# Attention with queries and keys as two fp32r parts in place of three bf16 ones, and two heads in the two halves of TensorE's rows

## What was changed

Queries and keys are split into two fp32r parts instead of three bf16 parts, so the middle step is gone, and for the first block of rows GpSimd makes the low part itself. The three products high x high, high x low and low x high take 48 rows, with two more rows for the parts of the maximum. Two such stacks lie in rows 0 to 63 and 64 to 127 of QT and KT: heads 0 and 1 of a group in the lower half, heads 2 and 3 in the upper. The scores for the maxima are issued as a matmul in one half of the rows and one in the other, into two banks; no fp32r matmul is narrower than 256 columns. The maxima of query tiles 4 to 7 are taken over two chunks of keys and combined. The constant rows of -1 are now 32 rows of each half, written by GpSimd after the weights are split. The positions of the maxima in the list of events come from a formula, and the second scores alternate between the halves. A few buffers of later stages have other addresses.

```diff
-PARTS = 3
+PARTS = 2
...
-STACK = 6 * HEAD_DIM
+STACK = 3 * HEAD_DIM
 ROWS = STACK + MAX_PARTS
+ROW_TILE = 64
+ROW_TILES = P // ROW_TILE
+PER_TILE = REP // ROW_TILES
+
+
+def tile_rows(n, first, last):
+
+    return slice(ROW_TILE * n + first, ROW_TILE * n + last)
...
-                    for part, ready in enumerate((staged_h, staged_m, staged_l)):
-                        sp.wait_ge(ready, item + 1)
+                    for part in range(PARTS):
+                        if part == 0:
+                            sp.wait_ge(staged_h, item + 1)
+                        elif item < LAST:
+                            sp.wait_ge(staged_l, item + 1)
+                        else:
+                            sp.wait_ge(last_staged_l, item - LAST + 1)
                         store_part(sp, item, part, staged, Q_dram, K_dram, early_stored, late_stored)
...
+                pool.wait_ge(w_split, NT)
+                for n in range(ROW_TILES):
+                    pool.wait_ge(v_set, 2 + n)
+                    nc.gpsimd.memset(KT[tile_rows(n, ROW_TILE // 2, ROW_TILE), :, :].bitcast(F32), -1.0).then_inc(v_set, 1)
+                pool.wait_ge(v_set, 4)
+                for n in range(BLOCKS - 1):
                     for i in range(PAIRS):
                         t = products[i]
                         if n < BLOCKS - 1:
@@ -298,8 +304,8 @@
                                                         ).then_inc(rotated, 1)
                         for item in items(n, i):
                             pool.wait_ge(staged_h, item + 1)
-                            nc.gpsimd.tensor_tensor(rotated_tile(item), rotated_tile(item), stage(item, 0), ALU.subtract
-                                                    ).then_inc(rest, 1)
+                            nc.gpsimd.tensor_tensor(stage(item, 1), rotated_tile(item), stage(item, 0), ALU.subtract
+                                                    ).then_inc(staged_l, 1)
...
-                def middle(item):
-                    act.wait_ge(rest, item + 1)
-                    nc.scalar.copy(stage(item, 1), rotated_tile(item)).then_inc(staged_m, 1)
...
                 def low(item):
-                    dve.wait_ge(staged_m, item + 1)
-                    dve.tensor_tensor(stage(item, 2), rotated_tile(item), stage(item, 1), ALU.subtract
-                                      ).then_inc(staged_l, 1)
+                    if item < LAST:
+                        return
+                    dve.wait_ge(staged_h, item + 1)
+                    dve.tensor_tensor(stage(item, 1), rotated_tile(item), stage(item, 0), ALU.subtract
+                                      ).then_inc(last_staged_l, 1)
...
-    for part, count in ((0, 3), (1, 2), (2, 1)):
-        rows = slice(HEAD_DIM * at, HEAD_DIM * (at + count))
+    for part, count in ((0, 2), (1, 1)):
         key = K_dram[g, HEAD_DIM * part:HEAD_DIM * (part + 1), cols]
-        sp.dma_start(KT[rows, slot, cols], key.unsqueeze(0).broadcast_to([count, HEAD_DIM, cols.stop - cols.start])
-                     ).then_inc(k_in, 16)
-        query = Q_dram[REP * g:REP * (g + 1), 0:HEAD_DIM * count, cols]
-        sp.dma_start(QT[rows, slot, :, cols], query.rearrange("h r n -> r h n")).then_inc(q_in, 16)
+        for n in range(ROW_TILES):
+            rows = tile_rows(n, HEAD_DIM * at, HEAD_DIM * (at + count))
+            sp.dma_start(KT[rows, slot, cols].bitcast(F32), key.unsqueeze(0).broadcast_to([count, HEAD_DIM, cols.stop - cols.start])
+                         ).then_inc(k_in, 16)
+            first = REP * g + PER_TILE * n
+            query = Q_dram[first:first + PER_TILE, 0:HEAD_DIM * count, cols]
+            sp.dma_start(QT[rows, slot, :, cols].bitcast(F32), query.rearrange("h r n -> r h n")).then_inc(q_in, 16)
...
-        SLOTS = [(0, (0, 1, 2, 3), P), (1, (0, 1, 2, 3), 2 * P), (2, (0, 1), 512), (2, (2, 3), 512),
-                 (3, (0, 1), 512), (3, (2, 3), 512)] + [(q, (j,), 1024) for q in range(4, 8) for j in range(REP)]
+        def chunk(q, c):
+
+            n = min((q + 1) * P - c * BLOCK, BLOCK)
+            return [(q, c, n, None)] if n <= 2 * P else [(q, c, n, h) for h in range(PER_TILE)]
+
+        SLOTS = [one for q in range(TILES) for c in range(1 + q // HALF) for one in chunk(q, c)]
...
-        STEPS = 4
+        STEPS = 3
+        HEAD_AT = (0, 2, 1, 3)
+        ONE_WIDE = 2 * P
...
-        MAX_AT = (-11.5, -11.47, -10.96, -10.58, -9.9, -9.73, -8.92, -8.69, -8.57, -8.25, -7.99, -7.62, -7.28, -6.96,
-                  -6.54, -6.14, -5.58, -5.16, -5.04, -4.23, -3.97, -3.12)
+        widths = [(4 if h is None else 2) * n + 70 for _, _, n, h in SLOTS]
+        MAX_AT = [-11.5 + NU * w / (sum(widths) + 600) for w in itertools.accumulate([0] + widths[:-1])]
...
+        def queries(g, j, q, count, last):
+
+            n, h = divmod(j, PER_TILE)
+            return QT[tile_rows(n, 0, last), g % KEPT, h, q * P:(q + count) * P]
+
+        def keys(g, j, a, b, last):
+            return KT[tile_rows(j // PER_TILE, 0, last), g % KEPT, a:b]
+
+        def heads_of(h):
+
+            return (0, 2, 1, 3) if h is None else (h, PER_TILE + h)
+
+        def place(j, h):
+
+            n, k = divmod(j, PER_TILE)
+            return n, ONE_WIDE * k if h is None else 0
...
-                        nc.scalar.activation(E[:, U % RING, j, :], score_bank(i), ACT.Exp, scale=SCALE
+                        nc.scalar.activation(E[:, U % RING, HEAD_AT[j], :], score_bank(i), ACT.Exp, scale=SCALE
...
-                    m, rest, part = mx[:, slot, :, :], mx_rest[:, slot, :, :], mx_part[:, slot, :, :, :]
+                    m, part = mx[:, slot, 0, :, :], mx_part[:, slot, :, :, :, :]
+                    both = m.rearrange("p (n h) q -> p n h q", h=PER_TILE)
                     if step == 0:
                         dve.wait_ge(s_read, IN_S[("max", g, NS - 1)] + 1)
+                        dve.tensor_tensor(m[:, :, HALF:TILES], m[:, :, HALF:TILES], mx[:, slot, 1, :, HALF:TILES],
+                                          ALU.max).then_inc(max_step, 1)
+                        return
+                    dve.wait_ge(max_step, base + step)
+                    if step == 1:
                         if g >= 2:
                             dve.wait_ge(s_ready, IN_S[("turn_max", g - 2)] + 1)
-                        dve.tensor_copy(part[:, 0, :, :], m).then_inc(max_step, 1)
+                        dve.tensor_copy(part[:, :, 0, :, :], both).then_inc(max_step, 1)
                     else:
-                        dve.wait_ge(max_step, base + step)
-                        if step == 2:
-                            dve.tensor_copy(part[:, 1, :, :], rest).then_inc(max_step, 1)
-                        else:
-                            dve.tensor_tensor(rest if step == 1 else part[:, 2, :, :], m if step == 1 else rest,
-                                              part[:, step // 2, :, :], ALU.subtract).then_inc(max_step, 1)
+                        dve.tensor_tensor(part[:, :, 1, :, :], both, part[:, :, 0, :, :], ALU.subtract
+                                          ).then_inc(max_step, 1)
...
+                        q, c, n_keys, h = SLOTS[k]
+                        found = mx[:, g % 2, c, :, q].rearrange("p (n h) -> p n h", h=PER_TILE)
+                        if h is None:
+                            scored = slot.rearrange("p n (h k) -> p n h k", k=ONE_WIDE)[:, :, :, 0:n_keys]
+                        else:
+                            found, scored = found[:, :, h], slot[:, :, 0:n_keys]
+                        dve.tensor_reduce(found, scored, AX_X, ALU.max).then_inc(s_read, 1)
...
-                    q, heads, step = SLOTS[k]
-                    flat = slot.rearrange("p b n -> p (b n)")
-                    for h, j in enumerate(heads):
-                        for a in range(0, (q + 1) * P, 512):
-                            b = min(a + 512, (q + 1) * P)
-                            to, diagonal = h * step, b == (q + 1) * P
-                            mm = pe.matmul(flat[:, to + a:to + b], QT[0:STACK, g % KEPT, j, q * P:(q + 1) * P],
-                                           KT[0:STACK, g % KEPT, a:b], start=True, stop=not diagonal)
-                            if diagonal:
-                                mm = pe.matmul(flat[:, to + b - P:to + b], ident_b[:, :], mask_s[:, :],
-                                               start=False, stop=True)
+                    q, c, n_keys, h = SLOTS[k]
+                    a = c * BLOCK
+                    diagonal = a + n_keys == (q + 1) * P
+                    heads = heads_of(h)
+                    for first in range(0, len(heads), ROW_TILES):
+                        pair = heads[first:first + ROW_TILES]
+                        for j in pair:
+                            n, at = place(j, h)
+                            wide = max(n_keys, ONE_WIDE)
+                            mm = pe.matmul(slot[:, n, at:at + wide], queries(g, j, q, 1, STACK),
```

(72 more changed lines are left out.)

43 lines of the change are left out of this document (12 added, 31 removed).

## The program it belongs to

```python
h = layernorm(x)
q, k, v = h @ Wq, h @ Wk, h @ Wv            # 32, 8, 8 heads of 16
q, k = rotary(q), rotary(k)
k, v = repeat(k, 4), repeat(v, 4)           # 4 query heads share a key head
scores = einsum('bhqd,bhkd->bhqk', q, k) / sqrt(16)
probs  = softmax(where(causal, scores, -inf))
x = x + einsum('bhqk,bhkd->bqhd', probs, v) @ Wo
x = x + (layernorm(x) @ L0_kernel + L0_bias)
x = x + decayed_linear_attention(layernorm(x))   # second layer, 32 heads of 128
x = x + lora_ffn(layernorm(x))
```

## Where the time went without the edit

| what | value |
|---|---|
| time, median of 3 (range) | 1006.23 us (1005.84 to 1007.56) |
| profiled execution: own time | 1005.3 us |
| profiled execution: span of the slowest core | 1003.7 us |
| TensorE matmul (PE) busy | 958.7 us, 96% of the span |
| VectorE (DVE) busy | 568.0 us, 57% |
| ScalarE (ACT) busy | 533.5 us, 53% |
| GpSimd (POOL) busy | 480.4 us, 48% |
| second scores (L831), first and last start | 100.0 and 330.2 us |
| granted TensorE clock, mean of the core | 0.996 of full speed |

### One profiled run, no edit

The page is one execution under the profiler, slowest core; times in us unless marked ns, Lnnn a source line. Parts: engine busy times, 40 slices in busy tenths (PEclk is TensorE's granted clock), DMA queues, the critical chain, the costliest instruction groups (busy, mean ns, idle before and its releaser), DMA issues.

```text
span 1003.7 us, 18100 instructions; the slowest of 8 cores (1001.5 to 1003.7 us)
## 1 busy us (share of the span) xinstructions
PE 958.7 (96%) x7126; PEld 780.5 (78%) x7126; DVE 568.0 (57%) x954; ACT 533.5 (53%) x930; POOL 480.4 (48%) x435
## 2 busy tenths in 40 slices
PE   3999999999999898989999999999999999999998
PEld 2887344444442577889999999999999999999996
DVE  4579877777872267645445545444544554454533
ACT  4430877777768444744464554545455455445432
POOL 5520241111134332657666765765766576575530
PEclk9999999999999999999999999999999999999999
DMA  6146122212310000231233134033223313413110
GB/s 204 53 111 140 60 40 62 60 25 62 82 28 2 11 1 2 84 105 57 92 106 88 61 106 126 26 108 121 67 82 106 102 47 105 127 38 107 52 28 22
DMA packets 41387, 72.94 MB, mean 73 GB/s; under 512 B 5686, under 2 KB 10998, under 8 KB 41303
## 3 DMA queue, kind: packets, MB, share of 16 engines
q1 hardware_dynamic: 41303, 71.78, 25.5%
HBM read 67.11 MB, written 4.46 MB: 71 GB/s over the span
## 4 chain that ended last, share of the span: by engine, by line
PE 55%; DVE 5%; POOL 3%; ACT 2%; issue 1%; DVEq 0%; ACTq 0%
PE bank L1836 21%; PE bank L1813 13%; PE bank L1924 5%; PE bank L1826 4%; PE bank L1885 3%; POOL l_qg_lo L1032 2%; PE bank L1285 2%; PE bank L1914 1%; PE bank L1900 1%; PE bank L1911 1%; POOL l_prior_keys_values L1464 1%; PE bank L2128 1%; PE bank L1901 1%; PE bank L1912 1%; DVE l_partial_sums L1670 1%
## 5 line engine op out<-in xcount | busy, mean ns | idle before, releaser
L769 DVE TENSOR_REDUCE att_max<-bank 128x1 f32<-128x640 f32 (+7 forms) x176 | 173.7, 1026 | 44.7 <-PE bank L810 43.0
L728 ACT ACTIVATE att_exp<-bank 128x512 f32<-128x512 f32 x288 | 162.0, 599 | 58.0 <-PE bank L831 54.2
L704 POOL TENSOR_SCALAR_AFFINE_SELECT att_exp<-att_exp 128x512 f32<-128x512 f32 x64 | 39.5, 634 | 194.3 <-ACT att_exp L728 194.2
L1689 DVE TENSOR_TENSOR l_prior_keys_values<-l_prior_keys_values,l_k_scales 128x256 f32<-128x256 f32 x96 | 100.8, 1089 | 38.1 <-ACT l_prior_keys_values L1553 38.0
L1032 POOL TENSOR_TENSOR l_qg_lo<-l_qg_raw,l_qg_hi 128x512 fp32r<-128x512 f32 x64 | 84.8, 1336 | 54.6 <-ACT l_qg_hi L1022 54.6
L1836 PE MATMUL bank<-l_kv_first_hi,l_rows 128*128 128x256 f32 x672 | 108.7, 284 | 0.0
L1836 PE MATMUL bank<-l_kv_second_hi,l_rows 128*128 128x256 f32 x672 | 107.9, 282 | 0.0
L831 PE MATMUL bank<-att_QT,att_KT 99*128 99x512 bf16 (+3 forms) x384 | 101.9, 329 | 4.2 <-ACT att_exp L728 1.1
L807 PE MATMUL bank<-att_KT,att_QT 96*128 96x512 bf16 (+3 forms) x384 | 95.9, 327 | 2.7 <-DVE att_max L769 1.7
L1836 PEld LDWEIGHTS bank<-l_kv_first_hi,l_rows 128*128 128x128 f32 x672 | 91.9, 188 | 1.6
L1836 PEld LDWEIGHTS bank<-l_kv_second_hi,l_rows 128*128 128x128 f32 x672 | 91.4, 188 | 1.8 <-ACT l_kept_products L1537 1.1
(11 more groups left out here) (281 smaller groups left out, 2127.8 us busy)
## 6 DMA issues: line engine op xcount, KB each, us to landing
l_qg_raw<-in_L_weights SPq DMA_DIRECT2D x64, 256.0 KB, 3.7
l_kv_first_raw<-in_L_weights SPq DMA_DIRECT2D x32, 256.0 KB, 3.9
l_decays<-in_decays SPq DMA_DIRECT2D x16, 512.0 KB, 6.0
l_out_raw<-in_L_weights SPq DMA_DIRECT2D x32, 256.0 KB, 3.0
l_kv_second_raw<-in_L_weights SPq DMA_DIRECT2D x32, 256.0 KB, 3.8
query_parts<-att_exp SPq DMA_DIRECT2D x24, 128.0 KB, 2.3
att_QT<-query_parts SPq DMA_DIRECT2D x7, 384.0 KB, 5.7
att_exp<-in_L_attn_qkv SPq DMA_DIRECT2D x7, 256.0 KB, 7.8
```

What stands on the lines that cost most here:

```text
L728: nc.scalar.activation(E[:, U % RING, j, :], score_bank(i), ACT.Exp, scale=SCALE).then_inc(e_ready, 1)
L769: dve.tensor_reduce(mx[:, g % 2, heads[0]:heads[-1] + 1, q], columns(slot, q, len(heads), step), AX_X, ALU.max).then_inc(s_read, 1)
L1689: ins = dve.tensor_tensor(keys, keys, buf.k_scales[:, HP * g:HP * g + HP, t:t + 1].broadcast_to([P, HP, P]), ALU.mult)
```

## Timing with the edit

Change in run time: +6.2%.

The kernel after the change takes 1069.57 us (median of 5 runs, 1063.36 to 1078.84) against 1006.23 us before. The ratio is 1.062, with a 95% interval of 1.056 to 1.068: it is 6% slower, where 993 us was forecast. The profiled execution took 1063.36 us. Some executions of any of these kernels show one die at a lower clock than the other, as the kernel before did once, at 1023.63 us, on the chip of experiments 7 and 8, so those two are read from cores 0 to 3.

What follows compares the result with a forecast made beforehand. PE was taken to set the pace from 100 to 330 us. About 9 us from groups, 2 from overlapping second scores and 3 at the projection's end sum to 14; less 1 for memset: 993 us, 977 to 1,008 in 8 of 10.

Steps and rivals of the forecast that it cites:

- every price at full clock: Attention, PE's stream: a bf16 matmul of 512 columns was priced at 0.22 us, one column at 0.42 ns.
- its strongest way to slower: Maxima: row halves do not overlap, 1.5 to 2.5 us more per group, about 1,024 us; slower had chance 0.17.
- That the two halves of the rows stream at once: Maxima: paired matmuls in separate row halves overlap, so a group takes 6.9 us in place of 9.4.
- The price of a group at full clock: Attention, group of four heads: 2.5 us less for the maxima, 1.3 us more for second scores, net 1.2 us less.
- 50 ns for each of 24 pairs: Maxima, per group: estimated cost for each pair to load and to meet the mask, taking 5.7 us to 6.9.
- 0.9 us for fp32r beside its widened columns: Second scores, per group: part of 1.3 us charged for 48 matmuls, slower narrow ones and 1,024 columns in widened diagonals.
- 9 us of gain over seven and a half: Attention: the net gain of 1.2 us per group, taken over seven and a half groups.
- That a few second scores overlap each other: Attention: a few second scores may run at the same time, saving 2 us more.
- A group's length: Attention: scores run from 100.0 to 330.2 us, so a group of four heads takes 28.8 us.
- Three microseconds earlier at the end of the projection: VectorE's last parts, running to 70.4 us behind ScalarE, GpSimd, ScalarE, end about 3 us earlier with one step less.
- GpSimd's two memsets of 5.37 us: Ahead of the rotation: GpSimd's longer memset may give 1 us of the gain back.

Runs made afterwards that it cites:

- experiments 7 and 8: The kernel before without the mask matmuls of the maxima, maxima and second scores using 48 rows (1162.48 us) and 66 rows (1101.26 us).

## Review

### Why the prediction was wrong

The forecast was 993 us; the kernel takes 1069.57 us, 6.2% more than before (interval 5.6% to 6.8%).

**The main cause: the change lets TensorE's clock fall.** Before, the cores' granted clock was 0.995 to 0.998. After it was 0.942 to 0.966 in the profiled execution: 71 to 123 us of each core's span at 1.2 GHz in place of 2.4, nearly all in the attention. There PE sets the pace, so a group of four heads that takes 31.57 us at full clock takes up to 38.4 us. On the slowest core about 46 of the 58 us lost go with the half clock, by a line through the eight cores. This is the step that failed first: the prediction took every price at full clock, because the kernel before had it in every stretch that was read; its strongest way to slower, row halves that do not overlap (1,024 us), was not what happened either.

**Why the clock falls: the score matmuls use 48 and 50 of 128 rows, as far as the runs show it.** With nothing changed in the kernel before but the rows of these matmuls, 48 in place of 96 and 99, the cores stood at half clock for 409 to 481 us and the kernel took 1241.46 us, a group 61.3 us in place of 30.2. The columns, the operands' type and the waits were those of before, so neither fp32r nor the new schedule is needed for the fall. The strongest rival was the drain that comes with each change between half rows and all rows. Alone it does not do it: with 32 such changes added to each group and the full rows kept, the clock held at 0.988 to 0.995 and the kernel took 1053.59 us. In the changed kernel without its masks, so with fewer changes, the clock was lower (0.932 to 0.948), not higher. Placement in one half is not required: in the kernel before with 66 rows, which do not drain, the clock was 0.982 to 0.994 with the masks and 0.884 to 0.932 without them.

**What stays open: how much of it in the changed kernel is PE's idle time.** The change also made PE wait more: 1.5 us in a group in place of 0.7, with idle times of 1.3 to 1.6 us before 110 us where the kernel before had at most 0.93. On every core the clock first fell 0.9 to 3.8 us after the start of one of these. Idle time and rows work together: at the same idle time of 0.93 us none of the eight cores fell with 96 and 99 rows, and six fell with 66 rows. And idle time does not keep the clock down: with 48 rows and no masks PE stood at half clock through 240 us in which it was never idle. No run shortened the idle times of the changed kernel, and none raised its rows with all else kept. That the rows are the cause there too is inferred, and so is their share. With the pairs undone, so that the maxima use one half at a time, its clock was lower still (0.882 to 0.916).

**That the two halves of the rows stream at once: right.** A pair of 384 columns and a single matmul of 384 columns both let the mask start 0.38 us later. The Trainium skill says the same in "TensorE: Matmul & The Clock Gate", section "Part 3: Packing small matmuls — row/col tiling": matmuls in distinct row groups run concurrently. With the pairs undone the kernel took 1163.64 us, part of it through a still lower clock.

**The price of a group at full clock: wrong in sign.** 1.2 us less was forecast, and a group went from 30.23 to 31.57 us, 1.34 more. Two terms failed. The first is what TensorE's work costs beside its columns. The prediction charged 50 ns for each of 24 pairs, 1.2 us, and 0.9 us for fp32r beside its widened columns. The maxima did stream 3.7 us fewer columns and the second scores 0.4 more, but PE was busy 0.5 us longer, so the rest took 3.8 us in place of 2.1. Part of it is a drain at each change between half rows and all rows. A pair of 384 columns behind full-height work holds back its masks for 0.38 us where its columns take 0.16, and from two masks to the next pair it is 0.21 us where their columns take 0.11. With the masks taken out of the changed kernel PE was busy 3.6 us less in a group, 1.7 of it the masks' columns and 1.9 these changes. In the kernel before, 32 changes there and back made a group 5.44 us longer, 0.17 us each. The Trainium skill, "TensorEngine Tiling (Array Packing)", section "Key Properties", states that changing the tiling mode drains the engine; the trace agrees.

The second term was not in the sum: PE waited 0.8 us more in a group, for ScalarE's exp. Without the masks it waited 3.0 us, so that a group took 29.55 us, only 2.0 less. Over the five groups in which both scores run the change lost 6.5 us, where the forecast had 9 us of gain over seven and a half.

**That a few second scores overlap each other: right, and not enough.** Two second scores of 512 columns in the two halves start together and the next matmul 0.34 us later (core 0, 210.23 us), where one after another their columns alone take 0.43. What this gave in all was not measured.

**A group's length: read wrongly.** The prediction divided the whole stretch of second scores by eight, 28.8 us. The last two distances between outputs, with few or no maxima beside them, are 25.5 and 17.3 us; a group with both takes 30.23 us.

**Three microseconds earlier at the end of the projection: wrong.** The step of splitting did vanish, and VectorE's last parts ended at 69.95 us in place of 70.44. But the first maxima started at 71.9 us in place of 70.8. PE runs 60 records of filler matmuls behind the projection's last one, and these are in the way. PE's row of the kernel after:

```profile
64.73 6.86 PE L61 MATMUL bank<-identity_f 128*128 128x128 f32 x60
```

They end at 71.59 us. Before the change they ran from 63.07 to 69.93 us, so a shorter chain on the other engines could have given 0.5 us at most, which the prediction did not look at. That they start 1.66 us later began early: the last weights were being split at 18.57 us in place of 17.49. GpSimd's two memsets of 5.37 us, for which the prediction charged 1 us, were not in the way: GpSimd waited 3.86 us for VectorE behind them.

### What to carry to other kernels

When a change puts matmuls into fewer rows, price it at both levels of the clock, and look at the granted clock of each stretch before the busy share: here a PE that was busy for 37 of 40 us got 170 matmul records done in place of 288. Overlap in separate rows is real, but each full-height matmul between them costs a drain, here 0.1 to 0.3 us; count the changes before the columns. When PE's work gets shorter, ask what it will wait for next: of the 3.6 us of work that PE was spared without the masks, 1.5 came back as waits for ScalarE. And taking full-height side work away can cost more than it gives: the kernel before with 66 rows took 1016.1 us with its masks and 1101.26 us without them.

### What the runs showed of the hardware that was not expected

- The granted clock went with the rows that the matmuls used, and not only with whether PE was busy: with 48 rows it was 0.50 while PE was busy for 61.0 of 61 us, and with 96 and 99 rows 1.00 at 39.3 of 40 us.
- The same idle time of PE, 0.93 us, went with a fall of the clock on none of eight cores with 96 and 99 rows and on six with 66 rows.
- Eight full-height fp32 fillers of 128 columns in each group of the changed kernel hardly raised the clock (0.956 to 0.969 against 0.942 to 0.966) and made a group at full clock 3.1 us longer.
- Taking out full-height bf16 masks of 128 columns went with a lower clock both at 66 rows (from at least 0.982 to at most 0.932) and in the changed kernel (0.932 to 0.948 against 0.942 to 0.966). In both, PE's idle times grew as well, so which of the two did it is open.
